# Expert weights cast to bf16: in memory during the attention, or on the way into SBUF

**Profiler page.** The page is one execution under the profiler, slowest core; times in us unless marked ns, Lnnn a source line. Parts: engine busy times, 40 slices in busy tenths (PEclk is TensorE's granted clock), DMA queues, the critical chain, the costliest instruction groups (busy, mean ns, idle before and its releaser), DMA issues.

```text
span 1783.0 us, 19118 instructions; the slowest of 8 cores (1771.1 to 1783.0 us)
## 1 busy us (share of the span) xinstructions
PE 1184.9 (66%) x6301; PEld 553.7 (31%) x6410; DVE 664.1 (37%) x1378; ACT 524.1 (29%) x562; POOL 251.3 (14%) x278
## 2 busy tenths in 40 slices
PE   0578696975310000006676999999999999989765
PEld 0233232321100000003332455555555555544322
DVE  4156687778460000002654122222222222214666
ACT  2058787798120000003330111111111111111222
POOL 5000000000000000000000233333333333213210
PEclk9798998988655555558889999999999999999887
DMA  9999999999999999995072512911924911668673
GB/s 238 134 109 113 108 112 118 119 124 117 122 121 128 121 126 120 121 133 194 36 254 99 176 46 84 398 61 54 387 95 141 353 55 41 225 230 258 215 249 139
DMA packets 59166, 270.70 MB, mean 152 GB/s; under 512 B 24846, under 2 KB 25230, under 8 KB 50704
## 3 DMA queue, kind: packets, MB, share of 16 engines
q0 software_dynamic: 38240, 185.37, 58.8%
q1 hardware_dynamic: 18528, 79.92, 12.5%
q10 hardware_dynamic: 2304, 4.20, 0.6%
HBM read 567.40 MB, written 123.47 MB: 387 GB/s over the span
## 4 chain that ended last, share of the span: by engine, by line
PE 52%; another core or an unknown queue 17%; DVE 9%; ACT 7%; issue 5%; DMA 5%; DVEq 3%; ACTq 0%; POOL 0%; SPq 0%; POOLq 0%
PE pg L659 10%; PE pu L665 10%; PE po L689 10%; ACT arg L768 4%; PE psc L466 4%; PE po L628 4%; PE pq L439 2%; PE pg L610 2%; DMA wrtb<-wrt 2%; PE pq L450 2%; PE pu L617 2%; DVE arg L947 2%; PE pth L678 1%; PE pB L497 1%
## 5 line engine op out<-in xcount | busy, mean ns | idle before, releaser
L610 PE MATMUL pg<-xmfm,wbuf 128*128 128x512 bf16 x340 | 85.7, 395 | 294.4 <-DMA wbuf<-wb 292.5
L768 ACT ACTIVATE arg<-arg 128x2048 bf16<-128x2048 bf16 x128 | 237.5, 1900 | 45.8 <-DVE arg L947 45.5
L359 POOL DMA_INDIRECT wbuf<-wb,idxw x152 | 150.5, 990 | 503.7 <-PE pu L665 232.0
L819 ACT ACTIVATE sg<-pg 128x384 bf16<-128x384 f32 (+1 forms) x161 | 91.9, 571 | 402.0 <-PE pg L659 290.9
L659 PE MATMUL pg<-wbuf,xT 128*128 128x512 bf16 (+1 forms) x917 | 201.9, 363 | 8.7 <-DMA wbuf<-wb,idxw 6.5
L665 PE MATMUL pu<-wbuf,xT 128*128 128x512 bf16 (+1 forms) x916 | 204.0, 362 | 1.0
L466 PE MATMUL psc<-arg,vspb 128*16 128x512 bf16 x512 | 147.7, 420 | 74.9 <-ACT arg L768 74.2
L689 PE MATMUL po<-wbuf,hT 128*128 128x512 bf16 x838 | 190.5, 379 | 1.9 <-DVE hT L1334 0.8
L1325 DVE TENSOR_TENSOR hb<-sg,pu 128x512 bf16<-128x512 bf16 (+1 forms) x117 | 75.3, 643 | 297.0 <-PE pu L665 294.2
L947 DVE TENSOR_TENSOR arg<-pjw,qw 128x2048 bf16<-128x2048 bf16 x128 | 154.4, 1223 | 46.5 <-PE psc L466 42.9
L1325 DVE TENSOR_TENSOR hsh<-sg,pu 128x512 bf16<-128x512 bf16 x44 | 29.8, 686 | 369.2 <-ACT sg L819 313.6
(11 more groups left out here) (171 smaller groups left out, 1132.3 us busy)
## 6 DMA issues: line engine op xcount, KB each, us to landing
wb<-wp POOLq DMA_DIRECT2D x18, 2048.0 KB, 408.1
wb<-wp POOLq DMA_DIRECT2D x9, 2816.0 KB, 461.7
eo_d<-yo SPq DMA_DIRECT2D x39, 512.0 KB, 2.8
wb<-wp POOLq DMA_DIRECT2D x9, 1536.0 KB, 434.0
x<-x SPq DMA_DIRECT2D x4, 2048.0 KB, 22.9
x_d<-x SPq DMA_DIRECT2D x16, 512.0 KB, 154.0
wbuf<-wb SPq DMA_DIRECT2D x4, 2048.0 KB, 133.8
x2t<-x_d SPq DMA_DIRECT2D x16, 512.0 KB, 12.7
```

The costliest lines, as they stand in the source:

```text
L359: e.indirect_dma_start(out=wbuf[b][:, PBASE[q]:PBASE[q] + PIECE[q]], out_offset=None, in_=d_wb[q], in_offset=bass.IndirectOffsetOnAxis(ap= ...
L610: r = e.matmul(pg[n % 2][:, 0:512], wb[:, o:o + 128], xmfm[g][:, k * 512:(k + 1) * 512], start=(k == 0), stop=(k == HC - 1))
L768: e.activation(arg[n % NARG][:], arg[n % NARG][:], AF.Tanh).then_inc(S["s_tanh"], 1)
L819: e.activation(sg[n % 2][:, 0:w], pg[n % 2][:, 0:w], AF.Silu).then_inc(S["s_silu"], 1)
```

**Old kernel.**

- time, median of 3 (lowest to highest): 1796.05 us (1794.68 to 1798.96)
- profiled execution: its own time: 1784.74 us
- its span on the slowest core (all cores): 1783.0 us (1771.1 to 1783.0)
- busy: TensorE products / VectorE / ScalarE / GpSimd: 1184.9 / 664.1 / 524.1 / 251.3 us
- DMA: moved, mean rate: 270.70 MB, 152 GB/s

**Task.**

```python
K, H, E, I = 16, 1024, 8, 1408
# attention, after a layer norm of x
x_pad = jnp.pad(inputs, ((0, 0), (pl, pr), (0, 0)))
proj, q = x_pad @ w2, inputs @ w1
score = jnp.squeeze(jnp.tanh(proj[:, idx] + q[:, :, None, :]) @ v, -1)   # 16 neighbours
output = jnp.einsum('btk,btkh->bth', softmax(score), x_pad[:, idx])
x = x + layernorm(output)
# experts, after a layer norm of x
topk_w, topk_idx = jax.lax.top_k(softmax(xf @ w_router.T), 2)            # normalized to sum 1
y = sum over the two experts e of token t:  w_te * (silu(xf @ wg[e]) * (xf @ wu[e])) @ wd[e]
y = y + (silu(xf @ wg_s) * (xf @ wu_s)) @ wd_s
x = x + layernorm(y)
```

**Change tried.** The sets are stored in another order (rows). Five sets are cast in memory at the start. The shared set, expert 0 and expert 7 are cast by a DMA from their f32 rows straight into the weight buffers; SyncE stores the shared set and expert 7 from there to memory, for the later loads. The sixth set (expert 4) is cast in memory by four DMAs, one ahead of each of steps 0 to 3. Odd steps take the blocks downward from 38 instead of upward from 19. Loads see only the rows whose casts were waited for.

```diff
+EORDER = [1, 6, 2, 5, 3, 4, 7, 0]
+R_LAST, R_FIRST, R_SHARED = 6, 7, 8
+NCAST, EARLY = 6, 5
...
         def block_of(s):
-            return s // 2 + NA * buf_of(s) if s < NJ - 1 else NJ - 1
+            if s == NJ - 1:
+                return NA
+            return s // 2 if s % 2 == 0 else NJ - 1 - s // 2
...
+            def store_weights(row, q, sem):
+                e.dma_start(out=d_wb[q][row * 128:(row + 1) * 128, :],
+                            in_=wbuf[1][:, PBASE[q]:PBASE[q] + PIECE[q]]).then_inc(S[f"{sem}{q}"], 16)
...
-            load_expert(E, "ld_s")
+            for q in range(NP):
+                e.wait_ge(S[f"ld_s{q}"], 16)
+                store_weights(R_SHARED, q, "st_s")
             for m in range(M1):
-                if m == 4:
-                    e.wait_ge(S["s_xm"], TT)
-                    e.wait_ge(S["st_x2"], 16 * TT)
-                    load_expert(0, "ld_e")
+                for q in {M0: (0, 1, 2), M0 + 1: (3,)}.get(m, ()):
+                    e.wait_ge(S[f"lw{q}_1"], 16)
+                    store_weights(R_LAST, q, "st_l")
...
-            for ei in [E] + list(range(E)):
-                rows = slice(ei * 128, (ei + 1) * 128)
+            def cast(row, q):
+                rows = slice(row * 128, (row + 1) * 128)
+                e.dma_start(out=d_wb[q][rows, :].rearrange("p (c j) -> (p c) j", j=1024),
+                            in_=d_wp[q][rows, :].rearrange("p (c j) -> (p c) j", j=1024)).then_inc(
+                    S[f"cv_{row}"], 16)
+
+            def cast_in(b, row, q, sem):
+
+                e.dma_start(out=wbuf[b][:, PBASE[q]:PBASE[q] + PIECE[q]].rearrange(
+                                "p (c j) -> p c j", j=1024),
+                            in_=d_wp[q][row * 128:(row + 1) * 128, :].rearrange(
+                                "p (c j) -> p c j", j=1024)).then_inc(S[sem], 16)
+
+            for row in range(EARLY):
                 for q in range(NP):
-                    e.dma_start(out=d_wb[q][rows, :].rearrange("p (c j) -> (p c) j", j=1024),
-                                in_=d_wp[q][rows, :].rearrange("p (c j) -> (p c) j", j=1024)).then_inc(
-                        S[f"cv_{ei}"], 16)
+                    cast(row, q)
...
             attention_over(e)
             e.wait_ge(S["s_z"], TT)
+            for q in range(NP):
+                cast_in(1, R_SHARED, q, f"ld_s{q}")
+            e.wait_ge(S["s_xm"], TT)
+            e.wait_ge(S["st_x2"], 16 * TT)
+            for q in range(NP):
+                cast_in(0, R_FIRST, q, f"ld_e{q}")
             e.wait_ge(S["t_u"], IC)
...
-            e.wait_ge(S["v_tab"], 1)
-            for ei in range(E + 1):
-                e.wait_ge(S[f"cv_{ei}"], 16 * NP)
             for q in range(3):
                 e.wait_ge(S["t_u"], (IC + 4, IC + 8, N0)[q])
-                load(1, q)
+                e.wait_ge(S[f"st_s{q}"], 16)
+                cast_in(1, R_LAST, q, f"lw{q}_1")
             e.wait_ge(S["v_idx"], 1)
...
             e.wait_ge(S["t_o"], 2 * M0)
-            load(1, 3)
+            e.wait_ge(S["st_s3"], 16)
+            cast_in(1, R_LAST, 3, "lw3_1")
+            e.wait_ge(S["v_tab"], 1)
             for s in range(NJ):
                 nxt = next_of(s)
+                if s < NP:
+                    cast(NCAST - 1, s)
                 if s + 3 < NJ:
                     e.wait_ge(S["t_xs"], s + 1)
                     gather(s + 3)
```

More of the change, by code:

```diff
@@ L60 @@
     "v_nmx", "s_exp", "v_ub", "t_utr", "v_wtb", "t_band", "v_bev", "s_z", "v_x2", "st_x2",
-    "cv_0", "cv_1", "cv_2", "cv_3", "cv_4", "cv_5", "cv_6", "cv_7", "cv_8",
+    "cv_0", "cv_1", "cv_2", "cv_3", "cv_4", "cv_5",
+    "st_s0", "st_s1", "st_s2", "st_s3", "st_l0", "st_l1", "st_l2", "st_l3",
     "ld_b0", "ld_b1", "ld_b2", "ld_b3",
@@ L264, in sync_program @@
             e.dma_start(out=cst[:], in_=d_cst).then_inc(S["ld_cst"], 16)
-            def load_expert(ei, sem):
-                e.wait_ge(S[f"cv_{ei}"], 16 * NP)
-                for q in range(NP):
-                    e.dma_start(out=wbuf[1 if ei == E else 0][:, PBASE[q]:PBASE[q] + PIECE[q]],
-                                in_=d_wb[q][ei * 128:(ei + 1) * 128, :]).then_inc(S[f"{sem}{q}"], 16)
+            def store_weights(row, q, sem):
+                e.dma_start(out=d_wb[q][row * 128:(row + 1) * 128, :],
+                            in_=wbuf[1][:, PBASE[q]:PBASE[q] + PIECE[q]]).then_inc(S[f"{sem}{q}"], 16)
             for tau in range(TT):
@@ L335, in gpsimd_program @@
                 S["ld_w"], 16)
-            for ei in [E] + list(range(E)):
-                rows = slice(ei * 128, (ei + 1) * 128)
+            def cast(row, q):
[9 more added lines that the diff above has]
+            for row in range(EARLY):
                 for q in range(NP):
-                    e.dma_start(out=d_wb[q][rows, :].rearrange("p (c j) -> (p c) j", j=1024),
-                                in_=d_wp[q][rows, :].rearrange("p (c j) -> (p c) j", j=1024)).then_inc(
-                        S[f"cv_{ei}"], 16)
+                    cast(row, q)
             def load_shared(q):
                 e.dma_start(out=wbuf[0][:, PBASE[q]:PBASE[q] + PIECE[q]],
-                            in_=d_wb[q][E * 128:(E + 1) * 128, :]).then_inc(S[f"ld_b{q}"], 16)
-            bc_xs, bc_w, bc_eo = [e.to_reg(n - 1) for n in (T, (E + 1) * 128, NJ * 128)]
+                            in_=d_wb[q][R_SHARED * 128:(R_SHARED + 1) * 128, :]).then_inc(
+                    S[f"ld_b{q}"], 16)
+            bc_xs, bc_eo = [e.to_reg(n - 1) for n in (T, NJ * 128)]
+            bc_w = {n: e.to_reg(n * 128 - 1) for n in (2, 4, NCAST, NCAST + 1)}
             def gather(j):
@@ L356, in load @@
             def load(s, q):
-                b = buf_of(s)
+                b, i = buf_of(s), s // 2
+                n = 2 * i if i <= 3 else NCAST + 1
+                if q == 0 and s % 2 == 0 and i <= 3:
+                    for row in (n - 2, n - 1):
+                        e.wait_ge(S[f"cv_{row}"], 16 * NP)
+                if s == 3:
+                    e.wait_ge(S[f"st_l{q}"], 16)
                 e.indirect_dma_start(
-                    out=wbuf[b][:, PBASE[q]:PBASE[q] + PIECE[q]], out_offset=None, in_=d_wb[q],
+                    out=wbuf[b][:, PBASE[q]:PBASE[q] + PIECE[q]], out_offset=None,
+                    in_=d_wb[q][0:n * 128, :],
                     in_offset=bass.IndirectOffsetOnAxis(
                         ap=idxw[:, block_of(s):block_of(s) + 1], axis=0),
-                    bounds_check=bc_w, oob_is_err=False).then_inc(S[f"lw{q}_{b}"], 16)
+                    bounds_check=bc_w[n], oob_is_err=False).then_inc(S[f"lw{q}_{b}"], 16)
             attention_over(e)
             e.wait_ge(S["s_z"], TT)
+            for q in range(NP):
[4 more added lines that the diff above has]
+                cast_in(0, R_FIRST, q, f"ld_e{q}")
             e.wait_ge(S["t_u"], IC)
@@ L1261, in tables @@
                 e.drain()
-                for lo, hi in ((0, NA), (NA, NJ)):
-                    e.tensor_tensor(b[:, lo + 1:hi], ej[:, lo + 1:hi], ej[:, lo:hi - 1], op=A.is_equal)
+                e.tensor_tensor(b[:, 1:NA], ej[:, 1:NA], ej[:, 0:NA - 1], op=A.is_equal)
+                e.tensor_tensor(b[:, NA:NJ - 1], ej[:, NA:NJ - 1], ej[:, NA + 1:NJ], op=A.is_equal)
+                rw = tb[:, 0:NJ]
+                e.tensor_scalar(rw, ej, 7.0, 7.0, op0=A.is_equal, op1=A.mult)
+                e.tensor_scalar(ij, ej, -2.0, 15.0, op0=A.mult, op1=A.add)
+                e.drain()
+                e.scalar_tensor_tensor(ij, ej, 2.0, ij, op0=A.mult, op1=A.min)
+                e.drain()
+                e.scalar_tensor_tensor(ij, ij, -2.0, rw, op0=A.add, op1=A.add)
                 e.drain()
@@ L1266, in tables @@
                 e.drain()
-                e.scalar_tensor_tensor(idxw[:], ej, 128.0, b, op0=A.mult, op1=A.add)
+                e.scalar_tensor_tensor(idxw[:], ij, 128.0, b, op0=A.mult, op1=A.add)
                 e.drain()
@@ L1467, in expert_pieces @@
 def expert_pieces(wg, wu, wd, wgs, wus, wds):
-    g = np.concatenate([wg, wgs[None]], axis=0).reshape(E + 1, HC, 128, I)
-    u = np.concatenate([wu, wus[None]], axis=0).reshape(E + 1, HC, 128, I)
-    d = np.concatenate([wd, wds[None]], axis=0).reshape(E + 1, IC, 128, H)
+    g = np.concatenate([wg[EORDER], wgs[None]], axis=0).reshape(E + 1, HC, 128, I)
+    u = np.concatenate([wu[EORDER], wus[None]], axis=0).reshape(E + 1, HC, 128, I)
+    d = np.concatenate([wd[EORDER], wds[None]], axis=0).reshape(E + 1, IC, 128, H)
     pieces = []
```

**Estimate beforehand.** Bound: TensorE idle 292.5 us before the shared expert while nine in-memory casts fill the DMA engines from 60 to 800 us. Sum: 1796 - 215 + 15 = about 1596; forecast 1592 us, range 1545 to 1640.

**Outcome.** Change in run time: -11.7%.

The changed kernel takes 1588.72 us (1582.53 to 1698.89, 4 executions) against 1795.82 us before: a ratio of 0.8835, 95% interval 0.8811 to 0.8858. In some executions of most kernels here, one of these four among them, the cores of a die showed a lower granted clock and took longer; they are left out of every comparison. The profiled execution took 1589.51 us, with a span of 1587.8 us on its slowest core.

A forecast was written before the change was run, and what follows sets the result against it.

The forecast's parts named there:

- 255 us gained at the start of the shared expert: Shared expert's start after the attention: with five sets of casts ahead, near 560 instead of 815, 255 us saved.
- The first expert step near 785: Start of the expert steps after the shared stage: near 785 against 1001, a saving of some 215 us.
- A cast into SBUF at 82 us a set, as in memory: Shared set's cast into SBUF: as fast as in memory, first quarter in about 20 us, last piece at about 622.
- The gathers, feared behind them near 760: Token gathers for the first steps: queued behind the first expert's cast and three pieces of the last expert's, to about 760.
- The sixth set costs 15 us: Steps 0 to 3: four cast pieces of about 20 us ahead of gathers, against 15.6 us steps, lose about 15 us.
- The rest of the steps cost what they did: Remaining steps, and the final stage: cost unchanged, since the order from both ends moves as many weights.
- The shared stage costs 186 us, and some 39 more for casts and stores behind it: Shared expert to first step: 186 us to near 746, then queued casts, gathers and stores delay the step to near 785.
- the 25 us put down for the stores of the shared weights: Before the first expert step: storing the shared weights to memory shares the DMA engines, some 25 us more.
- The other side: Three casts into SBUF on the path at half rate, 165 us a set: gain gone, about 1800 us; slower given 0.02.

**Why the prediction was right, and where two of its terms were not.**

**The main cause is the length of the queue of casts ahead of the shared expert's weights.** Before, TensorE stood idle for 292.5 us while nine in-memory casts kept the DMA engines full until 800 us. The load of the shared weights was not behind them in one queue: it stood in SyncE's own, and that moved little beside the casts. SyncE's 512 KB stores ahead of the load landed 28 to 36 us apart between 609 and 800 us, and its first piece, 2048 KB issued at 540.0, landed at 814.6, 6 us after the last cast (808.8). With five sets ahead the last cast landed at 475 us, before the attention ended at 497, and the shared expert started at 519 instead of 811 (median of the cores). The kernel before with only its queue cut to five sets, no cast into SBUF and the old order of blocks started the shared expert at 516 too, and was 4.8% faster (ratio 0.9516 against the change's 0.8835). With a sixth set in the queue of the changed kernel the start moved by 52 us, to 567.7. The new order of blocks alone was 0.6% slower (ratio 1.0061). The prediction had this mechanism, with 255 us gained at the start of the shared expert where 292 came.

**The rest of the gain lies between the shared expert and the steps, and how it divides is not shown.** With the queue cut but all nine sets awaited before the first gathers, GpSimd waited 255.2 us for the four late sets and the first expert step started at 910; in the changed kernel it started at 722. There three sets are cast straight into the weight buffers, one is cast in memory during the steps, and the first gathers wait for none of the late ones. Which of these it needs was not tried.

**That the forecast of 1592 us came so close to 1588.72 is luck: two errors cancel.** The first expert step came some 276 us sooner (998 to 722 by the medians of the cores) and not 215, and the steps lost 72 us and not 15.

- *The first expert step near 785.* It began at 722, some 60 us sooner: 40 at the start of the shared expert (519 instead of 560) and some 20 in its stage. The prediction took the end of the attention from SyncE's first weight load at 540 us. That was SyncE held up, not the attention: VectorE's last result for it stood at 497 in both kernels. Before, SyncE's issue of a 64 KB table right after it took 25.06 us and that of its four weight loads 148.07 us, with the engines full of casts; after, with the queue of casts empty, the table's issue took 0.33 us. The lines, three of before and two of after (start, us, instruction):

```profile
492.84 4.63 DVE L1014 TENSOR_TENSOR x<-x,bbuf 128x1024 f32<-128x1024 f32 x4 [1.72 <-ACT bbuf L756]
514.83 25.06 SPq L278 DMA_DIRECT2D iota_s<-iota  x1
539.98 148.07 SPq L269 DMA_DIRECT2D wbuf<-wb  x4
...
491.79 4.63 DVE L1051 TENSOR_TENSOR x<-x,bbuf 128x1024 f32<-128x1024 f32 x4 [1.72 <-ACT bbuf L793]
497.02 0.33 SPq L285 DMA_DIRECT2D iota_s<-iota  x1
```

  So the first cast into SBUF was issued at 497, and its data came in 20 us, as forecast, while the router's first part ran, which TensorE needed to 521 anyway: the cast cost nothing.
- *A cast into SBUF at 82 us a set, as in memory.* For the shared set this held: issued at 497.0, it had landed at 576.7, 79.6 us with stores of tokens and weights beside it. Expert 0's set took 58.4 us, from 623.1 to 681.5, and three pieces of expert 7's were there by 726 (their stores to memory were issued then). The gathers, feared behind them near 760, were issued at 714.0.
- *The sixth set costs 15 us.* The steps lost 72 us. Leaving the sixth set out gave back 56 us of the steps (49 us of time), leaving out the store of expert 7's weights 30 us (28 us of time), the two overlapping. The prediction priced the sixth set by the gathers of tokens behind it, which come three steps ahead. The failing step is that it left out the weight loads of every step. They go through the same queue, and even a load that moves nothing holds its step until the pieces ahead of it have passed: one issued at 729.4 us, behind 4864 KB of casts, let the products start at 781.3 after 30.6 us of waiting, where the median of these loads in the kernel before landed 3.0 us after its issue. All eight cores waited 30 to 33 us there, and 6 to 10 with the sixth set left out. Behind the idle time the clock was low too: 0.74 was granted in the window from 740 to 800, and right after the wait eight products took 3.57 us instead of 1.89. The Trainium skill (page "DMA: Bandwidth & Descriptors", section "Two DMAs through the same engine are not ordered") has it that within one queue of one DMA engine descriptors start in order; the trace agrees, with those 52 us from issue to product.
- *The rest of the steps cost what they did.* Not quite: blocks taken from both ends meet at the last step, which has one step's notice for its weights instead of two. On the four cores that wait longest there it is 17 to 21 us, on the others 3 to 7, against 4.5 to 8.1 near that place before. The kernel with only the new order shows the same wait (24.9 us on one core).
- *The shared stage costs 186 us, and some 39 more for casts and stores behind it.* It took 203.5 us, 16 more than before and some 20 less than allowed; the 25 us put down for the stores of the shared weights came from no row. The chain of waits runs through a store of normalized tokens that took 36.75 us beside the casts. Before, the first four such stores took 37 to 136 us, but in the time in which TensorE waited for its weights anyway. This was read from the chain and not tried by itself.

The other side, casts into SBUF at half the rate (165 us a set), was far off: they took 79.6 and 58.4 us a set.

The page "DMA: Bandwidth & Descriptors" of the Trainium skill (section "SWDGE vs HWDGE vs iDMA") says that only GpSimd's DMAs can cast, so that the casts could not go to another engine's queue; no run here shows that.

**What to carry to other kernels.**

Price a background transfer by everything that stands behind it in its queue, loads that move nothing included, and not by its bytes against the engines' spare time: one set of weights, 8448 KB, cost 56 us of the steps, although the engines were far from full later (from 860 us on, many fortieths of the span have them busy 1 to 7 tenths). Casting that set later still was not tried. Before a long idle wait for a DMA, count what was queued ahead of it and how much of that is needed by then; issue the rest later, in the order of use. Take the end of a stage from the engine that computes it, not from the issue of a DMA whose own queue may be full.

**What was not expected of the hardware.**

- The issue of a DMA was not short while casts kept the engines full: SyncE spent 25.06 us on one of 64 KB and 148.07 us on four of weights, against 0.33 us for the same 64 KB with the queue of casts empty.
- A cast from memory into SBUF was not slower than one from memory to memory, and once clearly faster: 79.6 and 58.4 us for a set of 8448 KB, against 82 us in the attention (an estimate from nine sets) and 83 to 95 us for four sets cast in memory beside the shared expert.
